# Full-depth tail and bias products and 256-column router products in a two-layer attention kernel

## The diff under test

The value tile and the probabilities of the third key block enter hi·lo with all 128 rows (the rows added hold the product of the two low parts). The tile of ones becomes zero but for its first two rows, and the bias product takes 128 rows of it and of `kb`. The router's matmuls read 256 columns from the start of each block of 136 on (into the next block, and past the last one) and write 256; the copy behind them still takes 136.

```diff
+        rlw_wide = PTf[:, :, DT * D:DT * D + (DT - 1) * (E_ + P) + CW]
...
-            pool.memset(ones[:], 1.0).then_inc(ones_done, 1)
+            pool.memset(ones[:], 0.0).then_inc(ones_done, 1)
+            pool.wait_ge(ones_done, 1)
+            pool.memset(ones[0:2, :], 1.0).then_inc(ones_done, 1)
...
-            act.wait_ge(ones_done, 1)
+            act.wait_ge(ones_done, 2)
...
-                                pe.matmul(psO[:], V[0:S2, 0, b, kt, :], PT[0:S2, 1, ring, kt, :], start=False,
+                                pe.matmul(psO[:], V[:, 0, b, kt, :], PT[:, 1, ring, kt, :], start=False,
                                           stop=True).then_inc(a.pv, 1)
...
-                    last = product(psS[tt % 2][:, 0:w], pair(xnT_hi, xnT_lo, d, slice(tt * P, (tt + 1) * P)),
-                                   hl(rlw, slice(d * w, (d + 1) * w)), d == 0, d == DT - 1)
+                    last = product(psS[tt % 2][:, 0:CW], pair(xnT_hi, xnT_lo, d, slice(tt * P, (tt + 1) * P)),
+                                   hl(rlw_wide, slice(d * w, d * w + CW)), d == 0, d == DT - 1)
...
-                            pe.matmul(dst, ones_r[0:2, :], kb[0:2, b, :], start=False, stop=True).then_inc(a.scores, 1)
+                            pe.matmul(dst, ones_r[:], kb[:, b, :], start=False, stop=True).then_inc(a.scores, 1)
...
-            pe.wait_ge(ones_done, 2)
+            pe.wait_ge(ones_done, 3)
```

## The program it belongs to

```python
x = x + L0_xattn(_layernorm(x), ctx, ...)   # 32 heads of 128, keys: 64 of ctx and 256 of x
x = x + L0_ffn(_layernorm(x), ...)          # base product + 8 experts of rank 16, top 2
x = x + L1_xattn(_layernorm(x), ctx, ...)   # 32 heads of 128, keys: 64 of ctx
x = x + L1_ffn(_layernorm(x), ...)          # silu(x @ gate.T) * (x @ up.T) @ down.T

# L0_ffn
probs = softmax(xf @ W_router.T)
topk_p, topk_i = top_k(probs, 2)
h = einsum('td,erd->ter', xf, lora_A)
lora_out = einsum('ter,eor,te->to', h, lora_B, w) * 2.0
out = xf @ W_base.T + b_base + lora_out
```

## The kernel as it stood

| | before |
|---|---|
| time, median of 3 runs | 1472.47 us (1470.21 to 1472.6) |
| span of the profiled execution | 1470.5 us |
| TensorE matmuls, busy | 1407.6 us (96%) |
| VectorE / ScalarE / GpSimd, busy | 876.3 (60%) / 713.4 (49%) / 512.0 us (35%) |
| TensorE share of the chain that ended last | 88% |
| 400 to 500 us: TensorE / VectorE busy, granted clock | 100.00 / 60.72 us, 1.00 |
| 1000 to 1100 us: TensorE / VectorE busy, granted clock | 100.00 / 73.55 us, 1.00 |
| start to start, 128-row products of 512 columns (at 501 us) | 0.23 us |
| start to start, 128-row products of 256 columns (at 1003 us) | 0.12 us |

### Profiler output for the unedited kernel

The page is one execution under the profiler, slowest core; times in us unless marked ns, Lnnn a source line. Parts: engine busy times, 40 slices in busy tenths (PEclk is TensorE's granted clock), DMA queues, the critical chain, the costliest instruction groups (busy, mean ns, idle before and its releaser), DMA issues.

```text
span 1470.5 us, 25271 instructions
## 1 busy us (share of the span) xinstructions
PE 1407.6 (96%) x7464; PEld 1190.3 (81%) x7464; DVE 876.3 (60%) x1834; ACT 713.4 (49%) x1926; POOL 512.0 (35%) x800
## 2 busy tenths in 40 slices
PE   5997999999999999999999898899999997999998
PEld 4896888888888888888887787788888885888886
DVE  6443656655566556565566658777777777344433
ACT  4554544444444444444444314666666664333332
POOL 0013554455444445545444405554444420001001
PEclk8999999999999999999999889999999999999999
DMA  5676001120012101120100202212222111332331
GB/s 192 192 234 188 30 23 30 50 64 29 21 37 67 32 29 29 45 67 30 29 0 1 66 7 84 81 64 76 75 75 68 54 44 48 109 93 86 108 101 70
DMA packets 82404, 100.21 MB, mean 68 GB/s; under 512 B 15856, under 2 KB 50736, under 8 KB 82224
## 3 DMA queue, kind: packets, MB, share of 16 engines
q1 hardware_dynamic: 82352, 99.57, 21.6%
HBM read 82.70 MB, written 16.84 MB: 68 GB/s over the span
## 4 chain that ended last, share of the span: by engine, by line
PE 88%; DVE 4%; SPq 2%; DMA 2%; ACT 2%; issue 1%; POOL 0%; POOLq 0%; ACTq 0%; DVEq 0%
PE bank L1380 27%; PE bank L1382 25%; PE bank L1381 25%; PE bank L1483 6%; PE bank L1514 2%; DMA vscr<-arena 2%; PE bank L1623 1%; PE bank L1630 1%; PE bank L1513 1%; PE bank L1417 1%; DVE xnT_lo L1055 1%; DVE xn L1048 1%; SPq L422 1%; DVE xres L1304 1%; DVE bn L1034 0%
## 5 line engine op out<-in xcount | busy, mean ns | idle before, releaser
L1380 PE MATMUL bank<-arena 128*128 128x320 f32 (+2 forms) x952 | 352.4, 370 | 12.9 <-DVE arena L1121 5.5
L1382 PE MATMUL bank<-arena 128*128 128x320 f32 (+2 forms) x952 | 339.3, 356 | 0.0
L1381 PE MATMUL bank<-arena 128*128 128x320 f32 (+2 forms) x952 | 338.3, 355 | 0.0
L1114 DVE TENSOR_REDUCE negmax<-bank 128x1 f32<-128x320 f32 x256 | 125.7, 491 | 244.6 <-PE bank L1382 244.6
L840 ACT ACTIVATE arena<-bank 128x384 fp32r<-128x384 f32 x256 | 125.9, 492 | 242.3 <-PE bank L1483 241.7
L1380 PEld LDWEIGHTS bank<-arena 128*128 128x128 f32 x952 | 180.2, 189 | 60.6 <-issue 29.8
L1380 PE MATMUL bank<-xnT_hi,arena 128*128 128x512 f32 x512 | 213.6, 417 | 7.5 <-DVE xnT_lo L1055 6.1
L1381 PEld LDWEIGHTS bank<-arena 128*128 128x128 f32 x952 | 180.8, 190 | 30.0
L1382 PE MATMUL bank<-xnT_lo,arena 128*128 128x512 f32 x512 | 203.2, 397 | 0.0
L1381 PE MATMUL bank<-xnT_hi,arena 128*128 128x512 f32 x512 | 202.9, 396 | 0.0
L1382 PEld LDWEIGHTS bank<-arena 128*128 128x128 f32 x952 | 180.4, 190 | 23.8
(11 more groups left out here) (141 smaller groups left out, 2464.8 us busy)
## 6 DMA issues: line engine op xcount, KB each, us to landing
wo_raw<-wo SPq DMA_DIRECT2D x24, 512.0 KB, 3.6
wq_raw<-wq SPq DMA_DIRECT2D x32, 256.0 KB, 2.6
wq_raw<-wq1T SPq DMA_DIRECT2D x32, 256.0 KB, 2.6
prob<-gateT SPq DMA_DIRECT2D x28, 256.0 KB, 2.9
prob<-upT SPq DMA_DIRECT2D x28, 256.0 KB, 3.4
wo_raw<-downT SPq DMA_DIRECT2D x28, 256.0 KB, 2.6
vscr<-arena SPq DMA_DIRECT2D x48, 128.0 KB, 2.1
arena<-kscr SPq DMA_DIRECT2D x16, 320.0 KB, 3.7
```

The source lines that it names most:

```text
L1114: dve.tensor_reduce(negmax[:, r, 0:1], psS[u % 2][:, 0:keys], AX, ALU.max, negate=True).then_inc(a.negmax, 1)
L1380: pe.matmul(dst, wT[0], mv_[0], start=first, stop=False)
L1381: pe.matmul(dst, wT[1], mv_[0], start=False, stop=False)
L1382: return pe.matmul(dst, wT[0], mv_[1], start=False, stop=last)
```

## A guess before measuring

The prediction took TensorE to bound both attention layers; terms of 24 (first attention), 21 (second) and 5 us (router) sum to 50 us, taking 1472.5 to 1422 us, with a range of 1408 to 1440.

## Timing with the edit

The kernel now needs 3.7% less time.

The changed kernel took 1416.33 us (median of 4 runs, 1415.03 to 1420.47) against 1471.34 us before (4 runs, 1469.66 to 1472.6): 0.963 of the time, 95% interval 0.9614 to 0.9645, 55.0 us less. The forecast was 1422 us.

A forecast was written before the change was run, and what follows sets the result against it.

The forecast's parts named there:

- That the row count makes the gaps, and that on the way in and out: Both attention layers: changing the row count into and out of the short product costs 0.40 us a step, 0.38 a tile.
- That TensorE's gaps are the step's time: Both attention layers: TensorE is busy throughout the stretches viewed, so a gap between two starts on it is step time.
- a softmax chain off TensorE: Second attention: with VectorE 74% busy, some of the 24.3 us may turn into waits for the softmax; 21 us taken.
- the cut to 21 us: Second attention: 0.38 us in each of 64 tiles is 24.3 us, of which 21 us was taken.
- The first attention's term: 64-row product in 64 steps: three starts go from 1.17 to 0.77 us, 25.6 us in all, 24 taken.
- The router's term: Router's 96 products at 256 columns: 5 us, mostly from the clock returning earlier; later tiles also wait for layer norm.
- at most 8 us: Router: 96 products starting about 0.20 us apart at half clock would take 0.12 us at full clock with 256 columns.
- The three terms: Savings forecast for first attention, second attention and router: 24, 21 and 5 us, 50 us in sum.

## Afterwards

### Why the prediction was right, and where a term of it was too small

**The main cause, shown.** 46.8 of the 57.3 us by which the two profiled spans differ come from TensorE no longer going from 128-row products to a shorter one and back. Before, the first attention had one 64-row product in each of 64 steps, and around it three starts took 1.17 us; with 128 rows they take 0.78. The second had a 2-row product in each of 64 tiles, and three starts went from 0.74 to 0.35 us (with four transposes behind the short product, the way to the next product went from 0.92 to 0.59 us). With the tail product alone at 128 rows the kernel took 1444.12 in place of 1472.48 us; with the bias product alone 1452.01 us; with the router's 256 columns alone 1464.64 us. The savings, 28.4, 20.5 and 7.8 us, are 56.7 us, and all three together gave 55.0 us.

**That the row count makes the gaps, and that on the way in and out: right.** The short product isn't slow by itself: with the 64-row one issued twice in a row the stretch of 64 steps grew by 0.22 us a step, about one ordinary start, and not by the 0.4 us or more that a second detour would have cost. With 96 rows in place of 128 the three distances were 0.32, 0.24 and 0.23 us, so what counts isn't a full array either. Where the detour's time goes is seen at the weight loads. Timeline of the kernel before, weight loads (PEld) around the 64-row product L1514, with the wait ahead of each in brackets:

```profile
505.36 0.18 PEld L1514 LDWEIGHTS bank<-arena 64*128 64x128 f32 x1 [0.25 <-issue]
505.36 0.50 PE L1514 MATMUL bank<-arena 64*128 64x512 f32 x1
505.78 0.19 PEld L1380 LDWEIGHTS bank<-arena 128*128 128x128 f32 x1 [0.24 <-issue]
505.79 0.50 PE L1380 MATMUL bank<-arena 128*128 128x512 f32 x1
```

And in the changed kernel, where L1517 is the same product at 128 rows:

```profile
500.10 0.19 PEld L1517 LDWEIGHTS bank<-arena 128*128 128x128 f32 x1
500.33 0.39 PE L1517 MATMUL bank<-arena 128*128 128x512 f32 x1
```

In the changed kernel the load starts 0.23 us ahead of its product, under the product before it, and so does the next one. Before, the load for the short product, and the one behind it, started only with their own product, after a wait of 0.25 and 0.24 us. With the 64-row product issued twice in a row, the load of the second one (L1515) was early again and only those at the two changes of row count were late (timeline of that run):

```profile
500.22 0.18 PEld L1514 LDWEIGHTS bank<-arena 64*128 64x128 f32 x1 [0.25 <-issue]
500.33 0.19 PEld L1515 LDWEIGHTS bank<-arena 64*128 64x128 f32 x1
500.56 0.38 PE L1515 MATMUL bank<-arena 64*128 64x512 f32 x1
500.88 0.19 PEld L1380 LDWEIGHTS bank<-arena 128*128 128x128 f32 x1 [0.36 <-issue]
```

The Trainium skill's page TensorEngine Tiling (Array Packing), section Key Properties, says that "Changing tiling mode (not just tile) drains the TensorE"; by its section Available Configurations the modes have 128, 64 or 32 rows. The trace agrees in that the loads at the two changes are held back, with 0.39 us for a way there and back between 512-column products; the 96-row product, which paid nothing, fits a mode of 128 rows.

**That TensorE's gaps are the step's time: right, with one stretch where they weren't.** VectorE was 74% busy in the second attention, and a softmax chain off TensorE was feared to keep part. The prediction took 0.38 us for each of 64 tiles, 24.3 us, and cut it to 21 for this. The tiles save 0.39 and 0.33 us in turn, 23 us for 64; 20.1 us came. The chain of waits of the changed kernel shows one place where some of it stayed, the first steps of that layer:

```profile
866.95 5.53 DVE xres L1307 x3
872.84 2.48 ACT prob L914 x16
...
889.86 0.71 DVE arena L1294
```

From the residual at 866.95 us to the split of the folded keys at 889.86 us the path lies mostly on VectorE and ScalarE. The same two events lay at 904.05 and 926.95 us before: 22.9 us each time, so there almost nothing was gained. By the starts of the bias products the first three steps (two tiles each) got 0.3 us shorter in all, and every later one about 0.70 us. So the cut to 21 us was near for two reasons, of which the prediction had named one, the chain off TensorE; the other, that the tile ahead of transposes saves only 0.33 us, it had not seen.

**The first attention's term: right, a little small.** It was put at 0.40 us a step and cut from 25.6 to 24 us in case; 26.7 us came, and nothing was held back. Each of the 63 steps from the first to the last tail product got 0.42 us shorter; 0.39 us of that lie in the three starts, and where the rest lies wasn't followed.

**The router's term: the mechanism right, the size off.** It was put at 5 us, "mostly from the clock returning earlier", because later tiles wait for layer norm and the routing chain runs beside the base product; 8.8 us came in that part of the kernel. From the first router product to the first base product it went from 24.8 to 17.3 us: the granted clock was back at 1.00 (2.4 GHz) before the last 72 of the 96 products began, which then started 0.12 us apart with no wait but the 1.1 us for layer norm ahead of them, and VectorE's routing was still done (829.6 us) before TensorE took it up (831.7 us). The bound of "at most 8 us" behind the 5 rested on starts 0.20 us apart, read off a count of 25 products in 5 us; the starts at the granted clock of 0.50 (half clock, 1.2 GHz) lie 0.213 us apart, which makes it about 9 us for 96 products. The prediction also left out that the base product behind had run its first microseconds at half clock; it went from 12.1 to 10.9 us. That the columns act by the clock and not by themselves is shown: with the kernel of before, 136 columns, behind 30 wide products, the clock stayed at 1.00 and 72 narrow products started 0.11 us apart.

The three terms came out at 26.7, 20.1 and 8.8 us where 24, 21 and 5 were forecast. The misses of the first and last together are most of why the time is 1416.33 and not 1422 us.

### What to carry to other kernels

Read the distance between starts, not durations, around the one product of an odd shape: a 64-row product cost, with its way in and out, 0.62 us here in place of 0.23 and a 2-row one 0.51 in place of 0.12, and filling them up with rows that add nothing (zeros, or a harmless product) took 0.33 to 0.39 us off each. If short products can't be filled up, put them next to each other: for two 64-row products the detour was paid once. When a whole stretch runs at half the granted clock, first ask what happened ahead of it and whether the products in it leave the clock there; the width of a product can pay by the clock alone, as the 256 columns did here.

### What the runs showed of the hardware

- A product over 64 rows took no longer in itself than one over 128: the second of two 64-row products added the ordinary 0.23 us. For 2 rows this wasn't run. The Trainium skill's page TensorE: Matmul & The Clock Gate, section Why this matters for your kernels, has a single product over 32 rows take the same time as over 128; the run with two 64-row products agrees for 64 rows, while the way there and back cost 0.39 us.
- At 1.2 GHz 136 and 256 columns both started 0.213 us apart; at 2.4 GHz 0.111 and 0.119 us.
- The clock fell to 0.50 in all these kernels near the start of the router, behind a stretch in which TensorE mostly waited for layer norm (before, it was busy for 1.5 us of the 4 from 828 to 832 us). With 136 columns it then stayed at 0.50 through the router (27 us before); with 256 it was back after some 3 to 6 us. In the kernels with the tail product alone, the bias product alone and the 64-row product twice it fell during the 17th, 19th and 22nd narrow product, while TensorE was busy; after the 30 wide products it didn't fall in 8 us of narrow ones. What decides when it falls isn't settled by these runs.
